# TensorE's program of two masked attentions: a loop over head pairs, or all heads written out

### Which function is being tuned?

```python
# layer 0 (16 heads); layer 3 is alike, with 8 heads, elu on the heads and a perceptron behind
seq = (x @ W_seq).reshape(N, H, DH)
score1 = jnp.einsum('nhd,d->hn', seq, a1)
score2 = jnp.einsum('nhd,d->hn', seq, a2)
scores = jax.nn.leaky_relu(score1[:, :, None] + score2[:, None, :], negative_slope=ALPHA)
scores = scores + (1.0 - adj)[None, :, :] * MASK_VAL
attn = jax.nn.softmax(scores, axis=-1)
hidden = jnp.einsum('hij,jhd->ihd', attn, seq).reshape(N, D_IN)
```

### What was edited?

TensorE's program in the attentions is generated for all units in a Python loop, in place of a loop on the engine over head pairs (8 passes in the first attention, 4 in the second). The waits compare with constants in place of registers. The increment of a semaphore that nothing reads, one ahead of each chunk, is gone (`settle`). The matmuls, their operands and their order stay the same.

```diff
-                with pe.Fori(0, heads // 2) as pair:
-                    for u in range(2):
-                        for n in range(NU):
-                            g = pair * (2 * NU) + (u * NU + n)
-                            p = (u * NU + n) % 2
-                            for c in range(2):
-                                pe.wait_ge(sums_out, 2 * g + c + 1)
-                                if n == 0 and c == 0:
-                                    pe.wait_ge(parts_ready, 2 * pair + u + 1)
-                                for b in range(NB):
-                                    if c == 0:
-                                        pe.wait_ge(other_made if separate else mask_made, NB * g + b + 1)
-                                    settle(pe)
-                                    for it in range(IT):
...
+                for g in range(G):
+                    head, n, p = g // NU, g % NU, g % 2
+                    u = head % 2
+                    for c in range(2):
+                        pe.wait_ge(sums_out, 2 * g + c + 1)
+                        if n == 0 and c == 0:
+                            pe.wait_ge(parts_ready, head + 1)
+                        for b in range(NB):
+                            if c == 0:
+                                pe.wait_ge(other_made if separate else mask_made, NB * g + b + 1)
+                            for it in range(IT):
...
```

More of the change, by code:

```diff
@@ new lines, in _ @@
+                for g in range(G):
[9 more added lines that the diff above has]
+                            for it in range(IT):
+                                opens_bank = b == 0 and it * region % 512 == 0
+                                out = ps[c][:, it, :]
+                                near = slice(c * CW + it * P, c * CW + (it + 1) * P)
+                                rows_of = slice(n * UW + c * CW + it * P, n * UW + c * CW + (it + 1) * P)
+                                for q in range(JB):
+                                    j = b * JB + q
+                                    width = side if separate else 2 * side
+                                    nc.tensor.matmul(out[:, 0:width], mask[p][:, j, near].bitcast(F8),
+                                                     parts[u][:, j, 0:width],
+                                                     start=(opens_bank and q == 0), stop=(j == T - 1),
+                                                     skip_group_check=True)
+                                    rest_of = other[p][:, j, near].bitcast(F8) if separate else \
+                                        adj8[:, j, rows_of]
+                                    b_terms = parts[u][:, j, side:2 * side] if separate else minus[u][:, j, :]
+                                    mm = nc.tensor.matmul(out[:, side:2 * side], rest_of, b_terms,
+                                                          start=False, stop=(j == T - 1),
+                                                          skip_group_check=True)
+                            mm.then_inc(masks_used, 1)
```

### What does the profiler show before the change?

The page is one execution under the profiler, slowest core; times in us unless marked ns, Lnnn a source line. Parts: engine busy times, 40 slices in busy tenths (PEclk is TensorE's granted clock), DMA queues, the critical chain, the costliest instruction groups (busy, mean ns, idle before and its releaser), DMA issues. The chain is left out here.

```text
span 1702.8 us, 37180 instructions
## 1 busy us (share of the span) xinstructions
PE 1472.8 (86%) x15478; PEld 1119.1 (66%) x15478; DVE 1055.4 (62%) x1491; ACT 884.4 (52%) x913; POOL 253.3 (15%) x330
## 2 busy tenths in 40 slices
PE   6976699998999685999659989989489999999698
PEld 3636699998999332444324434445389999999586
DVE  4356988888984474656442242233588788877473
ACT  2309998988982372111141110022698787876053
POOL 3620000000000132333220000058100000000023
PEclk9997899999999897999969989999699999999899
DMA  8501110110100324344310022200100000000123
GB/s 161 74 13 69 52 53 28 53 53 28 53 28 3 99 101 147 127 147 147 134 52 0 1 74 74 81 7 0 40 26 26 14 26 27 26 27 2 63 75 99
DMA packets 35636, 98.30 MB, mean 58 GB/s; under 512 B 3936, under 2 KB 4832, under 8 KB 31328
## 3 DMA queue, kind: packets, MB, share of 16 engines
q1 hardware_dynamic: 29776, 70.66, 12.5%
q0 software_dynamic: 5696, 25.17, 5.9%
HBM read 91.23 MB, written 17.17 MB: 64 GB/s over the span
## 5 line engine op out<-in xcount | busy, mean ns | idle before, releaser
L781 PE MATMUL att_ps_sums<-att_parts,all_ring 128*128 128x132 f16 (+1 forms) x6144 | 737.4, 233 | 90.1 <-issue 34.2
L601 ACT ACTIVATE all_ring<-att_s_wide,keep_step_bias 128x1024 fp8e4<-128x1024 f32 (+1 forms) x432 | 604.6, 1484 | 89.6 <-PE att_ps_sums L788 52.0
L781 PEld LDWEIGHTS att_ps_sums<-att_parts,all_ring 128*128 128x128 fp8e4 x6144 | 574.9, 99 | 93.3 <-issue 92.6
L788 PE MATMUL att_ps_sums<-att_minus,all_adj 128*128 128x66 f16 x4096 | 374.8, 195 | 0.0
L788 PEld LDWEIGHTS att_ps_sums<-att_minus,all_adj 128*128 128x128 fp8e4 x4096 | 368.3, 99 | 0.0
L788 PE MATMUL att_ps_sums<-att_parts,all_ring 128*128 128x195 bf16 x2048 | 362.2, 251 | 0.0
L666 DVE TENSOR_TENSOR all_ring<-all_ring,all_adj 128x2048 int32<-128x2048 int32 (+1 forms) x128 | 224.3, 1753 | 61.2 <-ACT all_ring L601 59.9
L788 PEld LDWEIGHTS att_ps_sums<-att_parts,all_ring 128*128 128x128 fp8e4 x2048 | 202.0, 99 | 0.7
L1093 PE MATMUL norm_prod_hi<-all_ring,all_values_or_sym 128*128 128x512 f16 x256 | 98.7, 385 | 34.1 <-PEq L1281 34.1
L653 DVE TENSOR_SCALAR all_ring<-att_s_wide,keep_neg_s 128x2048 uint8<-128x2048 f32 x80 | 101.0, 1280 | 38.8 <-PE att_ps_sums L788 35.5
L1093 PE MATMUL lin_prod_hi<-all_ring,all_adj 128*128 128x512 f16 x256 | 97.9, 382 | 20.7 <-DMA lin_bias<-in_b 20.7
(11 more groups left out here) (167 smaller groups left out, 1920.9 us busy)
## 6 DMA issues: line engine op xcount, KB each, us to landing
att_s_wide<-s_rows SPq DMA_DIRECT2D x16, 1024.0 KB, 4.7
lin_adj_rows<-in_adj POOLq DMA_DIRECT2D x16, 1024.0 KB, 5.1
att_s_wide<-s_rows SPq DMA_DIRECT2D x16, 512.0 KB, 3.7
all_ring<-in_x SPq DMA_DIRECT2D x16, 256.0 KB, 7.5
all_adj<-in_adj_t POOLq DMA_DIRECT2D x4, 1024.0 KB, 32.8
out_x<-in_x SPq DMA_DIRECT2D x16, 256.0 KB, 2.8
after_l<-out_x SPq DMA_DIRECT2D x16, 256.0 KB, 2.7
lin_x<-after_l SPq DMA_DIRECT2D x16, 256.0 KB, 2.9
```

The lines of the kernel that those rows point to most:

```text
L601: op = nc.scalar.activation(mask[g % 2][:, j, :].bitcast(F8), s1_wide[g % 2][:], ACT.Relu, bias=step_bias[:, j, g // NU:g // NU + 1], scal ...
L781: nc.tensor.matmul(out[:, 0:width], mask[p][:, j, near].bitcast(F8), parts[u][:, j, 0:width], start=(opens_bank and q == 0), stop=(j == T ...
L788: mm = nc.tensor.matmul(out[:, side:2 * side], rest_of, b_terms, start=False, stop=(j == T - 1), skip_group_check=True)
```

### How fast was the old version?

| what | value |
|---|---|
| time, median of 3 runs | 1703.85 us (1703.72 to 1708.27) |
| the profiled execution's time, its span | 1704.42 us, 1702.8 us |
| TensorE busy, ScalarE busy, VectorE busy | 86%, 52%, 62% of the span |
| matmuls of the first attention, first to last start | 140.4 to 555.8 us |
| matmuls of the second attention, first to last start | 1221.7 to 1596.1 us |
| idle time of TensorE ahead of L781 put down to "issue", both attentions | 34.2 us, 10 times, longest 4.3 us |

### What did the forecast say?

It took TensorE to set the pace in both attentions, with ScalarE the first's limit after the change. Savings of 27 us in the first and 12 us in the second summed to 39 us; forecast 1,665 us, range 1,656 to 1,679.

### Faster or slower?

The edit saved 2.9% of the run time.

The kernel with TensorE's program written out takes 1657.51 us (median of 4 runs, 1656.67 to 1658.76), against 1706.06 us for the kernel before in the runs beside it. The ratio is 0.9711, with a 95% interval of 0.9684 to 0.9739: some 48.5 us less.

What follows compares the result with a forecast made beforehand.

Steps and rivals of the forecast that it cites:

- The sum of 39 us: Both attentions, wholly on the path: 27 us saved in the first plus 12 us in the second.
- first term: First attention: a head pair falls from 50.1 us to 45.9 to 46.5, some 3.9 us won, times 7 jumps, 27 us.
- TensorE's seven waits: First attention: TensorE waits on issue 7 times, 27.0 us in all, 3.9 us each, read as the price of 7 jumps.
- register work: At TensorE's jumps back: named beside fetching the program again as part of the wait's price, with no size of its own.
- the removed increments and the waits against registers: TensorE's program in both attentions: removing these was claimed to save nothing that could be seen.
- the limit of the first attention: Without the jump, ScalarE was to set the first attention's pace, its own work being 45.9 us a head pair.
- The pair taken as the sample: First attention: one head pair on ScalarE, 197.40 to 247.49, 50.1 us, with 1.94 and 2.26 us idle.
- the wait plus the slow clock behind it: Both attentions: the gain was claimed to be less than this, as other engines are nearly as full; no size given.
- ScalarE's extra wait of 4.2 us: Second attention: ScalarE waits 8.68 us for TensorE at a head with a jump, 4.43 without; 3 jumps give 12 us.
- The way to slower: Both attentions: written-out code strains the program supply, 22 stalls in place of 10, 1,752 us; chance of slower 0.03.

### Why was the prediction right, and which term was off?

The forecast was 1,665 us, from 1,656 to 1,679, and 1657.5 us came out, only 1.5 us above the low end. The mechanism held. The sum of 39 us saved was too small against the measured 48.5, as its first term, for the first attention, was mis-sized.

The main cause: at each pass TensorE's loop jumped back over 1,024 matmuls and stood still until the start of the pass had been fetched again. With the slow clock behind the wait, this cost about 4.7 us for each of 7 jumps in the first attention and 4.1 us for each of 3 in the second; TensorE's stretch in the two attentions became 33.1 and 12.4 us shorter. With a loop of half as many passes, register waits and increments kept, the kernel took 1677.1 us, and the extra over the written-out one was 13.6 us by 3 jumps and 4.4 us by 1. Ten short jumps, over a lone increment, left both attentions as short as without any. The fetched packets of instructions tell the same: 137 with ten long jumps, 126 with four, 117 with ten short ones or none. The trace ties the wait to the fetch: at each of the ten long jumps of the kernel before, and of the four with half as many passes, a packet of the instruction queue ends 1.8 to 2.0 us before TensorE's next matmul starts (at the first jump the packet runs from 205.0 to 206.9 us, and the matmul starts at 208.74). What fills these 2 us is not shown.

The Trainium skill, in "Runtime: NRT & Kernel Launch", section "Instruction fetch mechanics", says that instructions are prefetched strictly in sequence, in 16 KiB blocks, and that a taken branch to a target which isn't held forces a fetch before execution goes on. By that rule a long jump back stalls, and a short one whose target is still held doesn't; this case's runs agree, with waits of up to 4.3 us at the long jumps and of at most 0.3 us in the steady part of the first attention with short ones.

Point by point:

- The prediction took TensorE's seven waits in the first attention for the price of its seven jumps back. Right as to the fetch. It named register work beside it; the short jumps, which compare and count in registers too, show that this part of it has no share that can be seen.
- It put the removed increments and the waits against registers at nothing. The increments put back alone gave 1658.4 us, so that held. Register waits without any jump weren't run; with all of them kept and four jumps in place of ten, the attentions became shorter by 19.5 and 8.0 us, and at that price a jump the ten explain 46.1 us, where 45.5 were measured.
- It expected ScalarE to be the limit of the first attention then. Right: over 320 us of it ScalarE is now busy for 320.00 us, TensorE's matmuls for 313.2.
- It expected a head pair to take 45.9 to 46.5 us of the first attention in place of 50.1, some 3.9 us won, times 7 jumps, 27 us. This is the mis-sized term: 33.1 us measured, 4.7 us a jump. Three small errors of some 0.3 us went one way. The pair taken as the sample, 50.1 us, was a short one: over five pairs of the kernel before, ScalarE's chunks start at 224.66 and 476.42 us, 50.35 us a pair. The pair after takes 45.6 us, under the range's low end: ScalarE's instructions overlap by some 0.1 us where it doesn't wait between them (one starts at 208.76 us and takes 0.61, and the next starts at 209.25), so its work got shorter with its two waits gone. And between the two ends of that range, and so a saving of 4.2 to 3.6 us, the middle was used, where ScalarE's idle time per jump, some 4.5 us, was the better measure: 22.4 us of waits for TensorE lay in those five pairs.
- It held the change to be worth less than the wait plus the slow clock behind it. Right, but by less than was assumed; part of the clock's price came back as well. It can be read from the kernel before, in the stretches behind one jump (busy time of each engine, then the granted clock as a share of 2.4 GHz):

```profile
204.80:208.70 3.90, 0.00 (x0) 0.00 (x0) 3.61 (x3) 3.90 (x3) 0.00 (x0) 1.00 0.03 4
208.70:210.00 1.30, 1.26 (x17) 1.29 (x18) 1.10 (x1) 1.30 (x3) 0.00 (x0) 0.55 0.05 13
210.00:211.00 1.00, 1.00 (x16) 1.00 (x14) 1.00 (x1) 1.00 (x1) 0.00 (x0) 0.50 0.00 0
211.00:212.00 1.00, 1.00 (x15) 1.00 (x14) 0.97 (x3) 1.00 (x2) 0.00 (x0) 0.50 0.00 0
212.00:213.00 1.00, 1.00 (x23) 1.00 (x22) 0.92 (x3) 1.00 (x1) 0.00 (x0) 0.88 0.00 0
213.00:214.00 1.00, 1.00 (x28) 1.00 (x25) 0.98 (x2) 1.00 (x2) 0.00 (x0) 1.00 0.07 16
```

  TensorE stands for 3.9 us, and then works at 1.2 GHz for most of 4 us, where it loses 1.3 x 0.45 + 0.5 + 0.5 + 0.12 = 1.7 us. A jump thus cost TensorE 5.6 us. Of these, 4.7 came back before ScalarE, without a gap, set the pace; so some 0.9 us a jump was lost to the next limit, ScalarE.
- In the second attention it expected ScalarE's extra wait of 4.2 us for TensorE at a head with a jump to come back whole, times 3, 12 us. Right: 12.4 us. TensorE stays the limit there, as ScalarE still waits 4.4 us for it at a head; the gain of 4.1 us a jump is the sum of a wait of about 2.4 us and 1.7 us of slow clock (behind the wait that ends at 1321.25 us the granted clock reads 0.73 for 0.8 us, 0.50 for 2 us and 0.51 for 1 us).
- The way to slower that it named, a supply of instructions that written-out code strains more, didn't occur: no wait on issue in the steady part of the first attention exceeds 0.3 us.

### What carries over to other kernels?

A wait on "issue" that comes once a pass, just where an engine's loop jumps back, points to the program's fetch: count such waits, and compare the count with the jumps. Here a long body in a loop paid for every pass, and a pass of twice the length halved the bill or more; a loop with few instructions did not pay. What written-out code is worth is the wait plus the time at the low clock behind it, up to the point where the next engine has no gap left, so read the idle time per pass of that engine over several passes, and not over one.

### What did the runs show of the hardware?

- A jump back over 1,024 matmuls, each with its weight load, cost two more packets of instructions (137 - 117 by 10) and a wait of TensorE of about 3.9 us in the first attention. In the second the wait was 2.4 us for as many matmuls (4 units of 256). A step between matmuls takes about 44 ns in the first and 87 ns in the second. The last packet to end before TensorE goes on starts 0.3 to 0.9 us after TensorE's last matmul in the first attention and 0.2 to 0.4 us before it in the second, so less of the fetch falls into the wait there. Matmuls already issued, with their longer steps, may be the reason; no run tested this.
- TensorE's clock read 1.00 up to and through a wait of 3.9 us and 0.50 behind it. The price came after the wait, and added nearly half of it again (1.7 to 3.9 us).
- A program of 8,192 matmuls in a row was supplied without a wait over 0.3 us in the steady part, at one matmul per 44 ns, and the transfers of instructions fell from 2.24 to 1.92 MB.
